# Linear attention per batch in column strips, and two result buffers in the expert stage, in a paired perceiver kernel

## The chip, the cores and the metric

The kernel runs on one NeuronCore of a Trainium2 chip. Its engines run side by side and meet only through semaphores: TensorE (PE, with its weight loads as PEld), VectorE (DVE), ScalarE (ACT), GpSimd (POOL), and SyncE (SP), which issues transfers. The metric is the device time of one launch in microseconds.

## What is computed

One layer over 128 batches of 32 queries, width 256, 16 heads of 16. All arithmetic is fp32, in part split into two fp32r terms.

```python
# cross-attention of x (128, 32, 256) to ctx (128, 257, 256): softmax over 257 keys
x = x + xattn(layernorm(x), ctx_1024, ...)
# causal linear attention inside each batch of 32 queries
q, k = elu(x @ Wq.T + bq) + 1, elu(x @ Wk.T + bk) + 1      # per head
numer = einsum('bhnd,bhnde->bhne', q, cumsum(k v^T, axis=n))
denom = einsum('bhnd,bhnd->bhn',  q, cumsum(k, axis=n))
x = x + (numer / (denom + 1e-6)) @ Wo.T + bo
# 8 experts, top 2 of them per token: W3(silu(x W1) * (x W2)), added with weights
x = x + ffn(layernorm(x), ...)
```

## The kernel before

The 4096 tokens are 32 tiles of 128 rows, four batches of 32 queries each. The first stage (about 1400 us) is a loop over tiles, `iterations`, with one `body(i)` on every engine. An iteration is cut into 16 units `u`, four per batch. In each unit TensorE works on the cross-attention of tile i (batch `b = u // 4`): `scores` and `transpose_probs` in even units, `values` in odd ones, and a part of `project` (keys and values of the next batch) in all. Between these stand, at fixed units, the pieces of two other tiles: of tile i-1 (`rest`) the end of the cross-attention and the linear attention, of tile i-2 (`late`) the output projection and the routing. So the cross-attention of one tile is paired with the linear attention of the one before. The order on each engine is the order in which the code is written; nothing is reordered.

What crosses engines in the cross-attention: `scores` (L1105) waits until ScalarE has taken the exponentials of the pair before (`exp_done`) and until GpSimd has made the batch's masked queries (`heads_done`, L573). VectorE takes the maximum (`negative_max`, L716), ScalarE the exponentials (L429), TensorE transposes (L1117), ScalarE copies (`copy_pt`, L397), TensorE multiplies with the values (L1132), and VectorE folds the result (`fold_o`, L731, L734), which the next batch's `values` waits for. In unit 0 VectorE inverts the sums (L883) after its maximum, GpSimd makes `stat_rows` from them (L619), and then the masked queries of the next batch.

The linear attention of a tile, from unit 8: `biases` (VectorE) gives `v_aug` (16 value columns and a column of ones per head) and `qk_phi`; `split_phi` (L263) spreads the queries over heads into `phi_heads`, one half on VectorE (unit 11), one on GpSimd (unit 10). TensorE then forms the scores of all 128 keys with all 128 queries, four heads at a time, in units 12 to 14 (L1281, four matmuls with 512 columns, alternately into `c_ps` and `f_ps`). `mask_scores` (VectorE, L867) multiplies each by a mask that is causal inside a batch and zero between batches, into `a_t`. `attend` (L1152) holds `a_t` of one head as weights and passes 17 columns of `v_aug`: eight heads in unit 15, eight in unit 0 of the next iteration. `merge_heads` (L757 to L761) divides in unit 1. `f_ps` also holds the next tile's queries, so the second score matmul waits for `q_out`, that is for ScalarE's copies at L411 and L412.

The second stage runs 71 expert tiles of 128 rows. Per tile TensorE transposes the rows (L1059), does two up projections (L1314), transposes the hidden rows (L1321) and projects down (L1333). VectorE weighs the result into `ye` (`copy_y`, L1027) and GpSimd adds it to `out` in HBM with an indirect transfer (`add_tile`, L686). `copy_y(t)` waits until transfer t-1 has landed (`ye_stored`), `down(t)` until `copy_y(t-1)` is done, and `add_tile(t)` for the transfer before, for `to_row` (L681) and for `ye`. The transfers go one at a time, since two could add to one row.

## Time and profile before

| | us |
|---|---|
| median of 3 runs (lowest, highest) | 1834.3 (1832.92, 1836.59) |
| the profiled execution | 1837.4 |
| its span, first to last instruction | 1835.6 |
| PE busy in the span | 1685.1 (92%) |
| DVE busy | 1078.4 (59%) |
| POOL busy | 871.7 (47%) |
| ACT busy | 844.6 (46%) |
| mean granted TensorE clock | 0.978 of full speed |

The profiled execution is one run. Its time stands 3.1 us over the median, and its span 1.8 us under its own time. Engines overlap, so busy times don't add up to the span.

### The profile page before, as it was taken

The numbers are of one execution on the slowest core, as the hardware profiler recorded it, in microseconds if no ns is written. First come the engines' busy times: TensorE is split into PE (matmuls) and PEld (weight loads), VectorE is DVE, ScalarE is ACT, GpSimd is POOL, SyncE is SP. The second block draws the span as 40 slices with busy tenths as digits, with TensorE's granted clock in tenths as the row PEclk, the third lists the DMA queues.
The fourth block names the chain that finished last, engine by engine and source line by source line (L and its number), as shares of the span: only waits on it lengthen the run. The fifth ranks groups of instructions, "written<-read, shape, count | busy, mean of one in ns | idle before, by whom it ended". The sixth has DMA issues, their size and how long they took to land. (4 is left out here: it accounts for less than half of the span.)

```text
span 1835.6 us, 48335 instructions
## 1 busy us (share of the span) xinstructions
PE 1685.1 (92%) x15066; PEld 1363.3 (74%) x15067; DVE 1078.4 (59%) x2717; ACT 844.6 (46%) x2457; POOL 871.7 (47%) x991
## 2 busy tenths in 40 slices
PE   6999999999999999999999999999995599999996
PEld 6777777777777777777777777777774488777875
DVE  2566666666666666666666666666654445545543
ACT  5555555555555555555555555555540122222221
POOL 4455555555555555555555555555542133333333
PEclk9999999999999999999999999999996799999998
DMA  4212111211111122112112112112116533232232
GB/s 129 62 55 61 57 54 55 71 54 58 59 54 57 58 62 61 54 55 60 57 54 65 61 54 63 54 54 60 57 36 210 134 52 51 47 52 49 49 52 34
DMA packets 89516, 115.87 MB, mean 63 GB/s; under 512 B 9616, under 2 KB 74640, under 8 KB 89360
## 3 DMA queue, kind: packets, MB, share of 16 engines
q1 hardware_dynamic: 70240, 84.78, 16.0%
q0 software_dynamic: 17520, 30.35, 7.5%
q10 hardware_dynamic: 1728, 0.37, 0.1%
q8 instruction: 17, 0.28, 0.1%
q14 instruction: 11, 0.09, 0.0%
HBM read 79.61 MB, written 35.86 MB: 63 GB/s over the span
## 5 line engine op out<-in xcount | busy, mean ns | idle before, releaser
L397 ACT COPY prob_t<-bank 128x512 f32<-128x512 f32 x256 | 150.3, 587 | 322.3 <-PE bank L1117 322.3
L429 ACT ACTIVATE prob<-score_ps,neg_max 128x257 f32<-128x257 f32 x512 | 239.9, 477 | 71.1 <-DVE neg_max L716 70.4
L716 DVE TENSOR_REDUCE neg_max<-score_ps 128x2 f32<-128x514 f32 x256 | 176.7, 690 | 135.7 <-PE score_ps L1105 135.6
L579 POOL TENSOR_TENSOR ctx_lo<-ctx_sb,ctx_hi 128x516 fp32r<-128x516 f32 x128 | 166.5, 1301 | 162.2 <-ACT ctx_hi L378 161.6
L1281 PE MATMUL bank<-phi_heads,qk_phi 128*128 128x512 f32 x256 | 130.6, 613 | 47.0 <-ACT q_hi L412 39.4
L723 DVE TENSOR_TENSOR k_lo<-bank,k_hi 128x258 fp32r<-128x258 f32 x256 | 107.6, 421 | 106.5 <-ACT k_hi L386 106.4
L1117 PE MATMUL bank<-ident_sb,prob 128*128 128x128 f32 x1024 | 168.5, 287 | 0.0
L263 POOL TENSOR_TENSOR phi_heads<-qk_phi,head_mask_sb 128x1024 f32<-128x1024 f32 x32 | 89.1, 2784 | 150.1 <-DVE qk_phi L914 150.1
L517 ACT CAST hid_hi<-score_ps 128x512 fp32r<-128x512 f32 x71 | 41.7, 587 | 237.2 <-PE score_ps L1321 237.2
L686 POOL DMA_INDIRECT out<-ye,to_row x71 | 111.1, 1565 | 81.3 <-DVE ye L1027 75.9
L386 ACT CAST k_hi<-bank 128x258 fp32r<-128x258 f32 x256 | 98.2, 384 | 110.3 <-PE bank L1086 110.3
L619 POOL TENSOR_TENSOR stat_rows<-inv_stat,query_eye_sb 128x1024 f32<-128x1024 f32 x32 | 61.1, 1910 | 177.7 <-DVE inv_stat L883 163.0
L1027 DVE TENSOR_SCALAR ye<-bank,row_info 128x256 f32<-128x256 f32 x71 | 34.4, 484 | 180.8 <-DMA out<-ye,to_row 180.6
L867 DVE TENSOR_TENSOR a_t<-bank,causal_sb 128x512 f32<-128x512 f32 x128 | 88.1, 688 | 81.6 <-PE bank L1281 81.6
L1117 PEld LDWEIGHTS bank<-ident_sb,prob 128*128 128x128 f32 x1024 | 107.8, 141 | 35.0 <-issue 0.2
L1086 PE MATMUL bank<-kv_hi,ctx_hi 128*128 128x256 f32 x512 | 126.9, 329 | 3.0 <-DVE k_lo L723 3.0
L1132 PEld LDWEIGHTS bank<-prob_t,v_sb 128*32 128x32 f32 x4096 | 70.8, 109 | 77.3 <-issue 65.0
L1086 PE MATMUL bank<-ctx_hi,kv_hi 128*128 128x258 f32 x512 | 127.7, 331 | 0.0
L1132 PE MATMUL bank<-prob_t,v_sb 128*32 128x64 f32 x4096 | 110.2, 225 | 18.3 <-DVE o_t L734 18.1
L388 ACT COPY v_sb<-bank 128x512 f32<-128x512 f32 x128 | 75.1, 587 | 106.9 <-PE bank L1086 106.9
L1152 PEld LDWEIGHTS bank<-v_aug,a_t 128*128 128x128 f32 x1024 | 119.8, 192 | 0.7 <-DVE a_t L867 0.6
L1152 PE MATMUL bank<-v_aug,a_t 128*128 128x17 f32 x1024 | 118.7, 258 | 0.0
(165 smaller groups left out, 4368.2 us busy)
## 6 DMA issues: line engine op xcount, KB each, us to landing
ctx_sb<-ctx_t SPq DMA_DIRECT2D x128, 257.0 KB, 3.2
phi_heads<-w_expert SPq DMA_DIRECT2D x32, 384.0 KB, 3.0
w_rest<-phi_heads SPq DMA_DIRECT2D x32, 384.0 KB, 2.3
expert_lo<-w_rest POOLq DMA_DIRECT2D x8, 1536.0 KB, 10.8
xe<-routed SPq DMA_DIRECT2D x71, 129.0 KB, 2.1
x_ln<-x SPq DMA_DIRECT2D x32, 128.0 KB, 2.4
x_res<-x SPq DMA_DIRECT2D x32, 128.0 KB, 2.8
out<-x SPq DMA_DIRECT2D x32, 128.0 KB, 1.7
```

Source lines behind the costliest of these rows:

```text
L386: nc.scalar.copy(k_hi[:, b % 2, k], bank_of[:, 0:M_EVEN]).then_inc(proj_out, 1)
L397: nc.scalar.copy(prob_t[:, v % 2], pt_ps[:].rearrange("p (g m n) -> p g m n", g=2, m=2))\
L429: nc.scalar.activation(prob[:, g], score_ps[:, half, 0:M], ACT.Exp, bias=neg_max[:, 2 * v + half:2 * v + half + 1], scale=1.0, accum_out=r ...
L579: nc.gpsimd.tensor_tensor(ctx_lo[:, b % 2], ctx_sb[:], ctx_hi[:, b % 2].bitcast(f32), ALU.subtract).then_inc(ctx_lo_out, 1)
L686: pool.indirect_dma_start(out.rearrange("t p d -> (t p) d"), bass.IndirectOffsetOnAxis(ap=to_row[:], axis=0), ye[:], None, compute_op=ALU. ...
L716: nc.vector.tensor_reduce(neg_max[:, 2 * v:2 * v + 2], score_ps[:, :, 0:M], AX, ALU.max, negate=True)\
L723: nc.vector.tensor_tensor(k_lo[:, b % 2, k], proj_ps[(b * 3 + k) % 2][:, 0:M_EVEN], k_hi[:, b % 2, k].bitcast(f32), ALU.subtract).then_inc ...
L1086: last = mm(to, held, moved, start=(s == 0), stop=(s == len(steps) - 1))
L1117: last = tr(pt_ps[:, k * P:(k + 1) * P], prob[:, v % 2 * 2 + half, m * P:(m + 1) * P], ident_sb[:])
L1132: last = mm(o_ps[32 * q:32 * q + 32, c * 2 * NQ:(c + 1) * 2 * NQ], v_sb[:, b % 2, m, c * P + 32 * q:c * P + 32 * q + 32], prob_t[:, v % 2, ...
L1152: last = mm(c_ps[:, h * (HD + 1):(h + 1) * (HD + 1)], a_t[:, h], v_aug[:, h], start=True, stop=True)
L1281: mm((c_ps, f_ps)[g2 % 2][:], qk_phi[:, C + c], phi_heads[:, c, half * JH:(half + 1) * JH].rearrange("p j n -> p (j n)"), start=True, stop ...
```

## The change

Three things change in the linear attention. First, TensorE scores each batch only with itself: for each half of the heads and each of the four batches one matmul with 32 key columns held, 256 columns passed, and 32 rows of `c_ps` written, the four batches in four column strips of the array; all eight stand in unit 12. One VectorE instruction then multiplies all heads with the mask, spreading each 32x32 block over the four batches of `a_t`. Second, `attend` holds the values, 32 columns per head (16 values, 16 ones), and passes the 128 columns of `a_t`, four heads in four strips, all 16 heads in unit 14. Third, the result has heads on partitions: ScalarE copies it out of `c_ps` in unit 15 (into `qk_min`, free by then), and TensorE transposes it back with four transposes in unit 0; `merge_heads` reads them from `f_ps`.

In the expert stage `ye` and `to_row` have two buffers each (the second `ye` is a part of `padding`), so that `copy_y(t)` waits for transfer t-2, and `add_tile` makes `to_row` ahead of the wait for the transfer before. The loops on VectorE and GpSimd take two tiles per turn.

```diff
-        v_aug = att("v_aug", [P, H, HD + 1])
+        v_aug = att("v_aug", [P, H, 2 * HD])
...
+        num_t = qk_min
...
-        ye = sb("ye", [P, D])
+        ye = [sb("ye", [P, D])[:], padding[:, 0:D]]
...
+                    if rest and u == 15:
+                        act.wait_ge(av_done, i)
+                        if not (isinstance(i, int) and i < 2):
+                            act.wait_ge(nt_done, i - 1)
+                        nc.scalar.copy(num_t[:], c_ps[:].rearrange("p (k n) -> p k n", k=G)).then_inc(num_out, 1)
...
-            def add_tile(t):
+            def add_tile(t, k):
+                pool.wait_ge(info_kept, t + 1)
+                apart(pool)
+                nc.gpsimd.tensor_copy(to_row[k][:], row_info[:, bass.ds(t, 1), 0]).then_inc(to_row_out, 1)
+                pool.wait_ge(to_row_out, t + 1)
+                pool.wait_ge(ye_out, t + 1)
                 if not first(t):
                     pool.wait_ge(ye_stored, 16 * t)
-                pool.wait_ge(info_kept, t + 1)
...
             def merge_heads(t):
-                dve.wait_ge(av_done, 2 * (t + 1))
-                ps = c_ps[:, 0:H * (HD + 1)].rearrange("p (h d) -> p h d", h=H)
+                dve.wait_ge(nt_done, t + 1)
+                ps = f_ps[:].rearrange("p (h d) -> p h d", h=H)
...
-            def mask_scores(t, g):
-                dve.wait_ge(sc2_done, t * G + g + 1)
-                src = (c_ps, f_ps)[g % 2][:].rearrange("p (j n) -> p j n", j=JH)
-                nc.vector.tensor_tensor(a_t[:, g * JH:(g + 1) * JH], src,
-                                        causal_sb[:].unsqueeze(1).broadcast_to([P, JH, P]), ALU.mult)\
+            def mask_scores(t):
+                dve.wait_ge(sc2_done, (t + 1) * C)
+                src = c_ps[:].rearrange("p (h n) -> p h n", h=H).unsqueeze(2).broadcast_to([P, H, BT, NQ])
+                msk = causal_sb[:].rearrange("p (b n) -> p b n", b=BT).unsqueeze(1).broadcast_to([P, H, BT, NQ])
+                nc.vector.tensor_tensor(a_t[:].rearrange("p h (b n) -> p h b n", b=BT), src, msk, ALU.mult)\
                     .then_inc(sc2_out, 1)
...
-                    if rest and u in (12, 13, 14):
-                        mask_scores(i - 1, u - 12)
+                    if rest and u == 13:
+                        mask_scores(i - 1)
...
-            def copy_y(t):
+            def copy_y(t, k):
                 dve.wait_ge(y_done, t + 1)
-                if not first(t):
-                    dve.wait_ge(ye_stored, 16 * t)
+                if not (isinstance(t, int) and t < 2):
+                    dve.wait_ge(ye_stored, 16 * (t - 1))
...
+            def batch_scores(t):
+                for c in range(C):
+                    pe.wait_ge((phi0_out, phi1_out)[c], t + 1)
+                    for b in range(BT):
+                        rows = slice(b * NQ, (b + 1) * NQ)
+                        last = mm(c_ps[rows, c * 2 * P:(c + 1) * 2 * P].rearrange("p (j n) -> p j n", n=NQ),
+                                  qk_phi[:, C + c, rows], phi_heads[:, c, :, rows], start=True, stop=True)
+                    last.then_inc(sc2_done, 1)
+
+            def attend(t):
+                pe.wait_ge(sc2_out, t + 1)
+                for k in range(G):
+                    for j in range(JH):
+                        h = k * JH + j
+                        last = mm(c_ps[32 * j:32 * j + 32, k * P:(k + 1) * P], v_aug[:, h], a_t[:, h],
+                                  start=True, stop=True)
                 last.then_inc(av_done, 1)
+
+            def numerators_back(r):
+                pe.wait_ge(num_out, r + 1)
...
+                for k in range(G):
+                    last = tr(f_ps[:, k * P:(k + 1) * P], num_t[:, k], ident_sb[:])
+                last.then_inc(nt_done, 1)
...
-                            if g2 == 1 and nxt:
-                                pe.wait_ge(q_out, i + 2)
...
+                    if rest and u == 12:
+                        batch_scores(t)
```

On TensorE, from the projection of unit 12 to that of unit 13 in the loop, before:

```order
L1086 MATMUL bank<-ctx_lo,kv_hi 128x258 x2
L1281 MATMUL bank<-phi_heads,qk_phi 128x512
L1142 MATMUL bank<-xn_t,w_sb 128x128 x4
L1132 MATMUL bank<-prob_t,v_sb 32x64 x8
L1086 MATMUL bank<-ctx_hi,kv_hi 128x258 x2
L1086 MATMUL bank<-ctx_hi,kv_lo 128x258 x2
L1086 MATMUL bank<-ctx_lo,kv_hi 128x258 x2
L1281 MATMUL bank<-phi_heads,qk_phi 128x512
```

and now:

```order
L1102 MATMUL bank<-ctx_lo,kv_hi 128x258 x2
L1171 MATMUL bank<-phi_heads,qk_phi 32x256 x8
L1158 MATMUL bank<-xn_t,w_sb 128x128 x4
L1148 MATMUL bank<-prob_t,v_sb 32x64 x8
L1102 MATMUL bank<-ctx_hi,kv_hi 128x258 x2
L1102 MATMUL bank<-ctx_hi,kv_lo 128x258 x2
L1102 MATMUL bank<-ctx_lo,kv_hi 128x258 x2
```

The score matmul of 512 columns ahead of the query projection has become eight of 256 columns with 32 rows out, and the one behind unit 13 is gone (so are the two of unit 14). On the same engine from unit 14 on, before (with two score matmuls, the values of unit 15 and the first half of `attend`):

```order
L1086 MATMUL bank<-kv_hi,ctx_lo 128x256 x2
L1281 MATMUL bank<-phi_heads,qk_phi 128x512 x2
L1132 MATMUL bank<-prob_t,v_sb 32x64 x8
L1086 MATMUL bank<-kv_hi,ctx_hi 128x256 x2
L1086 MATMUL bank<-kv_lo,ctx_hi 128x256 x2
L1086 MATMUL bank<-kv_hi,ctx_lo 128x256 x2
L1152 MATMUL bank<-v_aug,a_t 128x17 x8
```

and now:

```order
L1102 MATMUL bank<-kv_hi,ctx_lo 128x256 x2
L1181 MATMUL bank<-a_t,v_aug 32x128 x16
L1148 MATMUL bank<-prob_t,v_sb 32x64 x8
L1102 MATMUL bank<-kv_hi,ctx_hi 128x256 x2
L1102 MATMUL bank<-kv_lo,ctx_hi 128x256 x2
L1102 MATMUL bank<-kv_hi,ctx_lo 128x256 x2
```

`attend` (L1181, 16 matmuls with 128 columns passed) stands in one piece ahead of the values of unit 15. On VectorE from unit 12 to the loop's end, before (`neg_max` of units 12 and 14, `k_lo` of 13 and 14, four maskings):

```order
L716 TENSOR_REDUCE neg_max<-score_ps 128x2
L867 TENSOR_TENSOR a_t<-bank,causal_sb 128x512
L723 TENSOR_TENSOR k_lo<-bank,k_hi 128x258
L867 TENSOR_TENSOR a_t<-bank,causal_sb 128x512
L716 TENSOR_REDUCE neg_max<-score_ps 128x2
L731 TENSOR_SCALAR o_even<-bank,parity_sb 128x64
L734 SCALAR_TENSOR_TENSOR o_t<-bank,parity_sb,o_even 128x2x32
L723 TENSOR_TENSOR k_lo<-bank,k_hi 128x258
L867 TENSOR_TENSOR a_t<-bank,causal_sb 128x512 x2
```

and now:

```order
L726 TENSOR_REDUCE neg_max<-score_ps 128x2
L733 TENSOR_TENSOR k_lo<-bank,k_hi 128x258
L879 TENSOR_TENSOR a_t<-bank,causal_sb 128x2048
L726 TENSOR_REDUCE neg_max<-score_ps 128x2
L741 TENSOR_SCALAR o_even<-bank,parity_sb 128x64
L744 SCALAR_TENSOR_TENSOR o_t<-bank,parity_sb,o_even 128x2x32
L733 TENSOR_TENSOR k_lo<-bank,k_hi 128x258
```

One masking of 2048 elements now stands behind `k_lo` of unit 13 and ahead of the maximum of unit 14. On GpSimd, one expert tile in the loop with its waits, before:

```order
L679 REGISTER_ALU [waits ye_stored]
L681 ISA [waits info_kept]
L681 COPY to_row<-row_info 128x1
L686 DMA out<-ye,to_row 4224x256 [waits to_row_out,ye_out]
```

and now:

```order
L685 REGISTER_ALU
L687 ISA [waits info_kept]
L687 COPY to_row<-row_info 128x1
L693 REGISTER_ALU [waits ye_out,to_row_out]
L695 DMA out<-ye,to_row 4224x256 [waits ye_stored]
```

The wait for `ye_stored` has moved from ahead of the copy to the transfer itself.

## Rows read from the trace of the kernel before

**Rows 1.** Windows: engines' busy us (instructions), granted clock, DMA share, GB/s.

```profile
1000.00:1300.00 300.00, 283.30 (x2828) 229.14 (x2828) 191.18 (x490) 160.96 (x490) 161.80 (x182) 1.00 0.20 58
...
1400.00:1440.00 40.00, 13.93 (x56) 8.62 (x54) 18.17 (x80) 1.25 (x4) 9.04 (x12) 0.59 0.82 242
```

**Rows 2.** Lines by shape, 400 to 1300 us: busy us, mean ns, idle before.

```profile
L397 ACT COPY prob_t<-bank 128x512 f32<-128x512 f32 x168 | 98.6, 587 | 217.0 <-PE bank L1117 217.0
...
L867 DVE TENSOR_TENSOR a_t<-bank,causal_sb 128x512 f32<-128x512 f32 x84 | 57.8, 688 | 54.0 <-PE bank L1281 54.0
...
L263 DVE TENSOR_TENSOR phi_heads<-qk_phi,head_mask_sb 128x1024 f32<-128x1024 f32 x21 | 25.7, 1226 | 1.9
```

**Rows 3.** Timeline, TensorE, one iteration: start us, us, instructions [idle before].

```profile
1018.83 0.39 PE L1105 MATMUL score_ps<-k_hi,heads_hi 64*128 64x258 f32 x2
...
1020.60 1.02 PE L1281 MATMUL bank<-phi_heads,qk_phi 128*128 128x512 f32 x2
...
1021.45 1.05 PE L1142 MATMUL bank<-xn_t,w_sb 128*128 128x128 f32 x8
...
1025.17 1.13 PE L1281 MATMUL bank<-phi_heads,qk_phi 128*128 128x512 f32 x2 [1.39 <-ACT q_hi L412]
...
1026.23 0.39 PE L1105 MATMUL score_ps<-k_hi,heads_hi 64*128 64x258 f32 x2
...
1032.75 0.39 PE L1105 MATMUL score_ps<-k_hi,heads_hi 64*128 64x258 f32 x2
...
1034.53 1.85 PE L1152 MATMUL bank<-v_aug,a_t 128*128 128x17 f32 x16
...
1036.31 0.43 PE L1132 MATMUL bank<-prob_t,v_sb 128*32 128x64 f32 x16
...
1037.58 0.39 PE L1105 MATMUL score_ps<-k_hi,heads_hi 64*128 64x258 f32 x2
...
1038.13 0.42 PEld L1117 LDWEIGHTS bank<-ident_sb,prob 128*128 128x128 f32 x4
...
1039.65 0.43 PE L1132 MATMUL bank<-prob_t,v_sb 128*32 128x64 f32 x16
...
1042.80 0.39 PE L1105 MATMUL score_ps<-k_hi,heads_hi 64*128 64x258 f32 x2
```

**Rows 4.** Timeline, GpSimd and VectorE, the same iteration.

```profile
1018.51 2.91 POOL L263 TENSOR_TENSOR phi_heads<-qk_phi,head_mask_sb 128x1024 f32<-128x1024 f32 x1 [4.40 <-DVE qk_phi L914]
...
1022.05 0.68 DVE L716 TENSOR_REDUCE neg_max<-score_ps 128x2 f32<-128x514 f32 x1
...
1024.08 0.43 DVE L723 TENSOR_TENSOR k_lo<-bank,k_hi 128x258 fp32r<-128x258 f32 x1 [0.76 <-ACT k_hi L386]
...
1028.13 0.61 POOL L573 TENSOR_TENSOR heads_lo<-q_lo,scaled_mask_sb 128x256 fp32r<-128x256 f32 x1
...
1034.50 1.91 POOL L619 TENSOR_TENSOR stat_rows<-inv_stat,query_eye_sb 128x1024 f32<-128x1024 f32 x1 [5.75 <-DVE inv_stat L883]
...
1036.94 0.61 POOL L573 TENSOR_TENSOR heads_lo<-q_lo,scaled_mask_sb 128x256 fp32r<-128x256 f32 x1
...
1038.24 0.69 DVE L716 TENSOR_REDUCE neg_max<-score_ps 128x2 f32<-128x514 f32 x1 [0.90 <-PE score_ps L1105]
```

**Rows 5.** Chain of waits in the expert stage: start us, us, what.

```profile
1599.99 3.81 DMA out<-ye,to_row
...
1603.96 0.49 DVE ye L1027
...
1605.24 3.96 DMA out<-ye,to_row
```

**Rows 6.** The adding transfers of the expert stage (line 686): ns min/median/max, first and last start.

```profile
L686 POOL DMA_INDIRECT out<-ye,to_row x71: 1562/1562/1636, 1455.9 to 1827.9; - x71
```

**Rows 7.** Timeline, ScalarE, second and third expert tile.

```profile
1456.24 0.59 ACT L517 CAST hid_hi<-score_ps 128x512 fp32r<-128x512 f32 x1 [2.96 <-PE score_ps L1321]
...
1461.10 0.59 ACT L517 CAST hid_hi<-score_ps 128x512 fp32r<-128x512 f32 x1 [2.95 <-PE score_ps L1321]
```

More of the change, by code:

```diff
@@ L77, in perceiver @@
         padding = sb("padding", [P, ROW])
-        to_row = sb("to_row", [P, 1], i32)
+        to_row = [sb(f"to_row{k}", [P, 1], i32) for k in range(2)]
         expert_hi = sb("expert_hi", [P, E * W_EXPERT], f32r)
@@ L672, in _ @@
                 load_rest(e)
-            def add_tile(t):
+            def add_tile(t, k):
[4 more added lines that the diff above has]
+                pool.wait_ge(ye_out, t + 1)
                 if not first(t):
                     pool.wait_ge(ye_stored, 16 * t)
-                pool.wait_ge(info_kept, t + 1)
-                apart(pool)
-                nc.gpsimd.tensor_copy(to_row[:], row_info[:, bass.ds(t, 1), 0]).then_inc(to_row_out, 1)
-                pool.wait_ge(to_row_out, t + 1)
-                pool.wait_ge(ye_out, t + 1)
                 apart(pool)
                 pool.indirect_dma_start(out.rearrange("t p d -> (t p) d"),
-                                        bass.IndirectOffsetOnAxis(ap=to_row[:], axis=0), ye[:], None,
+                                        bass.IndirectOffsetOnAxis(ap=to_row[k][:], axis=0), ye[k], None,
                                         compute_op=ALU.add).then_inc(ye_stored, 16)
@@ L692, in _ @@
             pool.wait_ge(zero_in, 16 * (E + 2))
-            add_tile(0)
-            with pool.Fori(1, MOE_TILES) as t:
-                add_tile(t)
+            add_tile(0, 0)
+            with pool.Fori(0, MOE_TILES // 2) as k:
+                add_tile(2 * k + 1, 1)
+                add_tile(2 * k + 2, 0)
             pool.wait_ge(ye_stored, 16 * MOE_TILES)
@@ L925, in body @@
                         weigh(i - 2)
-                    if rest and u == 15:
-                        mask_scores(i - 1, 3)
                     if late and u == 3:
@@ L1035, in _, with tile_step @@
             hidden_rows_v(0)
-            with dve.Fori(1, MOE_TILES - 1) as t:
+            def tile_step(t, k):
                 hidden_remainder(t - 1)
@@ L1041, in _ @@
                 hidden_rows_v(t)
-                copy_y(t - 1)
+                copy_y(t - 1, k)
+            tile_step(1, 0)
+            dve.wait_ge(zero_in, 16 * (E + 2))
+            with dve.Fori(1, MOE_TILES // 2) as k:
+                tile_step(2 * k, 1)
+                tile_step(2 * k + 1, 0)
             hidden_remainder(MOE_TILES - 2)
@@ L1045, in _ @@
             hidden_rows_v(MOE_TILES - 1)
-            copy_y(MOE_TILES - 2)
+            copy_y(MOE_TILES - 2, 1)
             hidden_remainder(MOE_TILES - 1)
-            copy_y(MOE_TILES - 1)
+            copy_y(MOE_TILES - 1, 0)
         @block.tensor
@@ L1148, in _ @@
             query(0)
-            def attend(part):
-                for h in range(part * H // 2, (part + 1) * H // 2):
-                    last = mm(c_ps[:, h * (HD + 1):(h + 1) * (HD + 1)], a_t[:, h], v_aug[:, h],
-                              start=True, stop=True)
-                last.then_inc(av_done, 1)
+            def batch_scores(t):
[13 more added lines that the diff above has]
+                                  start=True, stop=True)
+                last.then_inc(av_done, 1)
+            def numerators_back(r):
+                pe.wait_ge(num_out, r + 1)
+                if isinstance(r, int) and r + 2 >= TILES:
+                    pe.wait_ge(rank_step, 4 * r)
+                    pe.wait_ge(v2_out, r + 1)
+                else:
+                    pe.wait_ge(q_out, r + 3)
+                for k in range(G):
+                    last = tr(f_ps[:, k * P:(k + 1) * P], num_t[:, k], ident_sb[:])
+                last.then_inc(nt_done, 1)
             pe.wait_ge(kv_lo_out, 1)
@@ L1191, in body @@
                             project(i + 1, 0, g)
-                    if rest and u == 15:
-                        pe.wait_ge(sc2_out, t * G + 3)
-                        attend(0)
+                    if rest and u == 14:
+                        attend(t)
                     if late and u == 0:
-                        pe.wait_ge(sc2_out, r * G + 4)
-                        attend(1)
+                        numerators_back(r)
                     if late and u == 2:
@@ L1210, in body @@
                         pe.wait_ge(stats_done, t + 1)
+                        if not (isinstance(i, int) and i < 2):
+                            pe.wait_ge(num_out, t)
                         for c in range(C):
@@ L1265, in body @@
                         transposed(f_ps, xn1, xt_done[0])
-                    if rest and u in (12, 13, 14):
-                        for g2 in ((0,), (1,), (2, 3))[u - 12]:
-                            if g2 % 2 == 0:
-                                pe.wait_ge((phi0_out, phi1_out)[g2 // 2], t + 1)
-                            if g2 == 0:
-                                pe.wait_ge(v2_out, t + 1)
-                            if g2 >= 2:
-                                pe.wait_ge(sc2_out, t * G + g2 - 1)
-                            if g2 == 1 and nxt:
-                                pe.wait_ge(q_out, i + 2)
-                            if g2 == 1 and late and not nxt:
-                                pe.wait_ge(rank_step, 4 * r + 2)
-                            c, half = g2 // 2, g2 % 2
-                            mm((c_ps, f_ps)[g2 % 2][:], qk_phi[:, C + c],
-                               phi_heads[:, c, half * JH:(half + 1) * JH].rearrange("p j n -> p (j n)"),
-                               start=True, stop=True).then_inc(sc2_done, 1)
+                    if rest and u == 12:
+                        batch_scores(t)
                     if nxt and u == 12:
```

13 lines of the change are left out of this document (7 added, 6 removed).

## The prediction

> **What bounds the kernel now.** I read the busy times first, then the windows by stage, then one loop iteration of the timeline in full, and last the chain of waits of the expert stage. In the first stage TensorE is busy 283.30 of 300 us at full granted clock, VectorE 191.18, the others less [rows 1]. That makes TensorE the bound to first order, but a busy TensorE says little on what a removed matmul is worth, since the units between it pass through other engines. So I cut the iteration at the starts of `scores`: unit 12 at 1018.83, unit 14 at 1026.23, unit 0 at 1032.75, unit 2 at 1037.58, unit 4 at 1042.80 [rows 3], and ask at each what was waited for. All the changed work lies between unit 12 and unit 2. The four steps are 7.40, 6.52, 4.83 and 5.22 us; the other units of the iteration are not touched. In the expert stage the chain of waits goes round through the adding transfer: transfer 3.81 us, then `ye` on VectorE 0.49, then the next transfer, 5.25 from start to start [rows 5]. Over the stage it is (1827.9 - 1455.9) / 70 = 5.31 us per tile [rows 6].
>
> **Unit 12 to unit 14, now 7.40.** Removed: the first score matmul (1020.60 to 1021.45, 0.85), and the second, which starts at 1025.17 after 1.39 idle for the query copies and ends with `scores` at 1026.23 (1.06) [rows 3]. That is 3.30, or 3.5 with the weight load that waits as well. Added: eight matmuls of 256 columns with 32 columns held. A full-width matmul of 512 columns takes about 0.85 in its two passes, so one of 256 takes 0.43, and eight 3.4 if they run one after another. The nearest row is `values` (L1132): 16 instructions of 64 columns in four strips, all within 0.43 us [rows 3]. One by one they would take 16 x 64/512 x 0.43 = 0.86. The 0.43 also holds the latency of the last one: the two passes at 1020.60 span 1.02 though the next work starts after 0.85, so 0.17. That leaves 0.26 for 0.86 of passes, with start and end in it: the four strips overlap. I take 3.4/4 = 0.86 for both halves together, and 0.1 for start and end. Bounds: 0.86 and 3.4. The second half needs GpSimd's part of `phi_heads`, which ends at 1018.51 + 2.91 = 1021.42 [rows 4], while the first half is through at about 1021.05. TensorE idles 0.45 there; before, unit 14 was the first to need it. The query projection then starts at 1022.05 in place of 1021.45, 0.6 later, and `scores` of unit 14 comes at 1026.23 - 1.06 - 1.5 + 0.6 = 1024.25. The exponentials it needs belong to the maximum of 1022.05 [rows 4] and are done at about 1023.7. Step: 5.4, gain 2.0.
>
> By the Trainium skill (TensorEngine Tiling (Array Packing), Key Properties) a change of tiling mode drains TensorE, which speaks against bursts of narrow matmuls between wide ones. The burst of 16 at 1036.31 had such a change at either end and is over within 0.43 us [rows 3], so the trace leaves no more than 0.2 us for both. By the rule the two new bursts would cost up to 0.4 us an iteration, 12 us in all; by the row half of that, which is the 0.1 at each end above.
>
> **Unit 14 to unit 0, now 6.52.** Two score matmuls and the first half of `attend` go. But the masking becomes one instruction. 512 elements take 688 ns [rows 2]; a multiplication by a spread operand of 1024 takes 1226 [rows 2], so 1.05 ns per further element, and 2048 take 1226 + 1024 x 1.05 = 2.30 us. It reads one operand from PSUM as the 688 ns row does; its access pattern has one more level, which no row shows, and I give that nothing (bound above: twice the price). It stands behind `k_lo` of unit 13, which waits for ScalarE and starts at 1024.08 [rows 4] on a path that the change leaves alone. So it runs from about 1024.45 to 1026.75. TensorE, with `scores`, transposes and projection done at about 1025.9, waits until 1026.85 for it, and `attend` (32 passes of 128 columns in four strips, 0.86, and 0.1) ends at 1027.8. The maximum of unit 14 now queues behind the masking, at 1026.65, and behind that the fold that `values` of unit 15 waits for. From the start of a maximum to that of such `values` it takes 1039.65 - 1038.24 = 1.41 [rows 3, 4]. So `values` starts at 1028.06, and with its 0.36 and the projection's 0.71 `scores` of unit 0 comes at 1029.15. It also needs the masked queries of GpSimd, which are ready at 1028.13 + 0.61 = 1028.74 [rows 4]; these hang on the query copies, which stay where they were. Step: 4.9, gain 1.6. The stall of the query copies is thus replaced by one behind the masking, and 0.4 us behind it lies the next, GpSimd's.
>
> **Unit 0 to unit 2, now 4.83.** The second half of `attend` goes (1034.53 to 1036.31, 1.78) and four transposes come, 0.42 as in 1038.13 [rows 3]. I count no gain here. `scores` of unit 2 opens a batch and waits for GpSimd: `stat_rows` runs 1034.50 to 1036.41 after waiting 5.75 us for VectorE's inversion, the masked queries until 1036.94 + 0.61 = 1037.55, and `scores` starts at 1037.58 [rows 3, 4]. That inversion stands behind the maximum of unit 0, so the whole chain starts with `scores` of unit 0 and keeps its 4.83 us, whatever TensorE does. ScalarE's copy out of `c_ps` (0.59 for 128x512 [rows 2]) and the transposes lie under it: the copy can end at about 1030.5, TensorE reaches the transposes at 1030.8, and the merge on VectorE is over before the maximum of unit 2. Without that cover the copy would cost its 0.59 and the transposes 0.42.
>
> **Unit 2 to unit 4** keeps its 5.22. Sum per iteration: 2.0 + 1.6 = 3.6 us. There are 31 passes in which another tile's cross-attention runs beside; the last attention, behind the loop, I take as no gain. 31 x 3.6 = 112 us.
>
> **Expert stage.** With two buffers `ye` (0.49) leaves the chain, and the copy of the row numbers was not its latest part. The chain becomes 5.31 - 0.49 = 4.82 us per tile. The other limit is TensorE: between the second and third tile, before transfers held anything up, `hid_hi` starts at 1456.24 and 1461.10, 4.86 us apart [rows 7]. The two limits nearly meet, so I take 4.88 with a little jitter: 70 x (5.31 - 4.88) = 30 us. Bounds: 5.31 (no gain) and 4.86 (32 us).
>
> **Sum.** 112 + 30 = 142. The profiled execution took 1837.4, so 1695; it stood 3 us above the median of the runs, so I forecast 1692. A kernel like this can be told from no change at about 0.2%, 4 us.
>
> **Rivals.**
> - *All that TensorE gets rid of is gained.* Removed 3.5 + 1.7 + 1.8 + 1.8 (unit 12 and 13, the two score matmuls of unit 14, both halves of `attend`), added 0.96 + 0.96 + 0.42: 6.5 us per iteration, 200 us, with the experts 1604. It needs masking, fold and GpSimd's chain to be hidden, and rows 4 shows the last one releasing `scores` already. 6 in 100.
> - *The masking costs more than its 2.30 us,* through its pattern or since GpSimd is at work beside it; each us is one us per iteration, also through the fold. With 1.5 us more the time is 1692 + 46 = 1738. Against it: both price rows have spread operands too. 13 in 100.
> - *The expert chain keeps its length,* the overhead between landing and next start (5.25 - 3.81 - 0.49 = 0.95 [rows 5]) growing by what was hidden under `ye`. At 5.15 per tile the gain is 11 and the time 1711. 13 in 100.
> - *The clock falls.* TensorE's busy share goes from 0.94 to about 0.88. At 13.93 of 40 us busy the granted clock was 0.59 [rows 1]; at 0.94 it was full. A stretch of 3 us an iteration at half speed gives 1692 + 93/2 = 1738. 3 in 100.
> - *The strips don't overlap.* Then the scores take 3.4 and `attend` 32 passes of 128 columns 3.4 us. In unit 12 the idle 0.45 goes and 2.0 come, in unit 14 `attend` runs from 1027.9 to 1031.4 in place of 1027.8: `scores` of unit 0 at 1032.5, nearly as now. The loop gains 0.3 us an iteration, and the time is about 1795. The row of `values` speaks against it. 2 in 100.
> - *Slower: the masking runs at a quarter of the rate,* 4.2 ns an element for its spread PSUM operand, 8.6 us in place of 2.3. Everything behind it shifts by 6.3, an iteration gets 2.7 us longer: 84 us lost, 30 gained, 1888. It decides from 2.3 + 3.6 + 30/31 = 6.9 us on, three times the price. Both price rows run at about 1.05 ns with spread operands. 2 in 100.
>
> The Trainium skill (TensorE: Matmul & The Clock Gate, Packing small matmuls) gives 2.38 for three column strips of 512 columns, some 3 for four; by it each burst would take 1.15 us in place of 0.86, 0.3 more in unit 12 and hidden behind the fold in unit 15: an estimate of 9 us more, inside the range.
>
> **How the numbers follow.** The forecast has 60 in 100; its own range is 1678 to 1712, from 4.0 to 3.1 us per iteration with some jitter of the experts. The range for 8 in 10 reaches to the dear masking and the long expert chain, 1668 to 1735. Faster by over 0.2% is every case but the last; for what I have not seen I leave as much again: 0.95, within 0.2% 0.02, slower 0.03.
>
> **What would show it.** Right: the 2048-element masking at about 2.3 us; bursts L1171 and L1181 of about 1 us each; steps between `scores` of about 5.4, 4.9, 4.8, 5.2; `scores` of unit 2 still released by GpSimd; idle TensorE ahead of `attend`; expert tiles 4.9 us apart with VectorE no longer waiting for the transfer. Wrong: a shorter step from unit 0 to 2, a masking over 3 us, passes of one strip following one another, or `ye` still ended by the transfer.

## The result, and the profile after

The changed kernel takes 1654.87 us (median of 4 runs, 1654.41 to 1655.96) where the kernel before takes 1834.28 (4 runs). The ratio is 0.9022, 95% interval 0.9006 to 0.9037. The forecast was 1692 with a range from 1668: 142 us of gain were foretold, 179 came. The profiled execution has a span of 1652.6 us against 1835.6, so 183.0 us have to be placed.

First the windows of the changed kernel, loop and expert stage. The columns are as in [rows 1]: the length, the busy us of PE, PEld, DVE, ACT and POOL with their instructions, the granted clock, the DMA share, GB/s.

```profile
900.00:1200.00 300.00, 286.64 (x3281) 232.01 (x3281) 208.99 (x526) 184.81 (x558) 180.85 (x202) 1.00 0.21 66
1304.00:1640.00 336.00, 335.62 (x2072) 292.21 (x2070) 196.92 (x414) 100.80 (x207) 121.77 (x138) 1.00 0.35 54
```

TensorE's busy share in the loop did not fall to 0.88; it rose from 283.30 to 286.64 of 300 us. In the expert stage nothing but TensorE is left as the bound.

Next the timeline of one iteration, TensorE alone, to be held against [rows 3]. `scores` has become L1121, `batch_scores` is L1171, `attend` L1181, the transposes L1194.

```profile
913.63 0.39 PE L1121 MATMUL score_ps<-k_hi,heads_hi 64*128 64x258 f32 x2
...
915.49 1.43 PE L1171 MATMUL bank<-phi_heads,qk_phi 128*32 128x256 f32 x16
...
916.84 1.16 PE L1158 MATMUL bank<-xn_t,w_sb 128*128 128x128 f32 x8
...
919.21 0.39 PE L1121 MATMUL score_ps<-k_hi,heads_hi 64*128 64x258 f32 x2
...
921.56 1.08 PE L1181 MATMUL bank<-a_t,v_aug 128*32 128x128 f32 x32 [0.42 <-DVE a_t L879]
...
922.76 0.43 PE L1148 MATMUL bank<-prob_t,v_sb 128*32 128x64 f32 x16
...
924.03 0.40 PE L1121 MATMUL score_ps<-k_hi,heads_hi 64*128 64x258 f32 x2
...
925.81 0.60 PE L1194 MATMUL bank<-ident_sb,qk_min 128*128 128x128 f32 x4
...
926.34 0.43 PE L1148 MATMUL bank<-prob_t,v_sb 128*32 128x64 f32 x16
...
927.62 0.39 PE L1121 MATMUL score_ps<-k_hi,heads_hi 64*128 64x258 f32 x2
```

And VectorE and GpSimd in the same iteration, against [rows 4].

```profile
918.88 0.43 DVE L733 TENSOR_TENSOR k_lo<-bank,k_hi 128x258 fp32r<-128x258 f32 x1 [1.35 <-ACT k_hi L390]
...
919.22 2.28 DVE L879 TENSOR_TENSOR a_t<-bank,causal_sb 128x2048 f32<-128x2048 f32 x1
...
921.42 0.68 DVE L726 TENSOR_REDUCE neg_max<-score_ps 128x2 f32<-128x514 f32 x1
...
922.96 0.61 POOL L582 TENSOR_TENSOR heads_lo<-q_lo,scaled_mask_sb 128x256 fp32r<-128x256 f32 x1
...
925.78 1.91 POOL L628 TENSOR_TENSOR stat_rows<-inv_stat,query_eye_sb 128x1024 f32<-128x1024 f32 x1 [2.21 <-DVE inv_stat L894]
...
928.23 0.61 POOL L582 TENSOR_TENSOR heads_lo<-q_lo,scaled_mask_sb 128x256 fp32r<-128x256 f32 x1
```

Look at the last row. GpSimd's `heads_lo` ends at 928.84, and `scores` of unit 2 started at 927.62 without it. Before, the two stood 0.03 us apart (1037.55 and 1037.58), which the prediction took for a wait. It was none. A batch has four units, and `scores` stands in the even ones: unit 0 takes the first half of the heads, unit 2 the second half of the same batch, with masked queries that unit 0 had waited for already. The `heads_lo` at 1036.94 was for the batch that opens at unit 4. What the code makes `scores` of unit 2 wait for is ScalarE's exponentials of the pair before, and these were done 2.0 us ahead of its start before and 0.7 us ahead of it now.

The steps from `scores` to `scores`, read off the whole trace (medians over the iterations; the forecast in the third column):

| step | before | forecast | after | gain |
|---|---|---|---|---|
| unit 12 to 14 | 7.40 | 5.4 | 5.58 | 1.82 |
| unit 14 to 0 | 6.52 | 4.9 | 4.82 | 1.70 |
| unit 0 to 2 | 4.83 | 4.83 | 3.58 | 1.25 |
| unit 2 to 4 | 5.21 | 5.22 | 5.22 | 0 |
| whole iteration | 42.90 | 39.3 | 38.12 | 4.77 |

Of the 183.0 us, 143.4 stand ahead of the last `scores` of the loop (1367.07 before, 1223.64 now). That is a little under 31 x 4.77 = 148, since the last pass, which has no queries of a next tile, gains nothing up to there. The first adding transfer comes 150.6 us earlier, so 7.2 more lie between the two: 3.1 at the end of the last pass, 1.0 in the attention of the last tile, and 3.3 between these two, in work that the change left alone and that ran at a granted clock of 0.58 before and of 0.74 now (0.2 are lost again behind). The remaining 32 is the expert stage, first its transfers, against [rows 6], then a piece of the chain of waits (start us, us, what).

```profile
L695 POOL DMA_INDIRECT out<-ye,to_row x36: 1562/1562/1635, 1305.3 to 1645.1; - x36
L695 POOL DMA_INDIRECT out<-padding,to_row x35: 1562/1562/1599, 1310.6 to 1640.6; - x35
```

```profile
1407.38 0.44 PE score_ps L1344 x4
1407.82 1.41 PE bank L1337 x6
1409.23 0.22 PE score_ps L1075 x2
1409.45 1.41 PE bank L1356 x12
1410.87 1.38 PE bank L1337 x6
1412.24 0.44 PE score_ps L1344 x4
```

The period is (1645.1 - 1305.3) / 70 = 4.854 us, down from 5.314, and it is TensorE's: the chain has no transfer in it (1407.38 to 1412.24 is one tile, 4.86), where [rows 5] went round through the transfers.

### The profile page after: what moved, and what is told of

It is laid out like the page before. It is cut to its first block and busy times, and to the rows that moved or that the text cites. A ratio compares the mean times of both kernels' runs of the same rounds, so it can differ in the third digit from the quotient of the medians.

```text
span 1652.6 us, 48792 instructions
## 1 busy us (share of the span) xinstructions
PE 1527.4 (92%) x15450; PEld 1255.7 (76%) x15451; DVE 1068.2 (65%) x2621; ACT 862.3 (52%) x2489; POOL 872.4 (53%) x991
## 5 line engine op out<-in xcount | busy, mean ns | idle before, releaser
L1028 DVE TENSOR_TENSOR hid_lo<-score_ps,hid_hi 128x512 fp32r<-128x512 f32 x71 | 49.1, 692 | 126.4 <-ACT hid_hi L526 126.4
L695 POOL DMA_INDIRECT out<-ye,to_row x36 | 56.3, 1565 | 121.7 <-DVE ye L1036 83.4
L695 POOL DMA_INDIRECT out<-padding,to_row x35 | 54.7, 1564 | 107.3 <-DVE padding L1036 87.5
L1102 PE MATMUL bank<-ctx_hi,kv_lo 128*128 128x258 f32 x512 | 103.1, 283 | 0.0
L1102 PE MATMUL bank<-ctx_lo,kv_hi 128*128 128x258 f32 x512 | 103.1, 283 | 0.0
L433 ACT ACTIVATION_READ_ACCUMULATOR prob<-score_ps,neg_max 128x1 f32 x512 | 103.0, 201 | 0.0
L1102 PE MATMUL bank<-kv_lo,ctx_hi 128*128 128x256 f32 x512 | 102.7, 282 | 0.0
```

What stands on the lines that cost most here:

```text
L433: nc.scalar.activation(prob[:, g], score_ps[:, half, 0:M], ACT.Exp, bias=neg_max[:, 2 * v + half:2 * v + half + 1], scale=1.0, accum_out=r ...
L695: pool.indirect_dma_start(out.rearrange("t p d -> (t p) d"), bass.IndirectOffsetOnAxis(ap=to_row[k][:], axis=0), ye[k], None, compute_op=A ...
L1102: last = mm(to, held, moved, start=(s == 0), stop=(s == len(steps) - 1))
```

## The experiments

The changed kernel was taken apart first, then the step that failed was tested, then the costs of which the gain is made.

**Each half alone.** e1 is the changed kernel with the expert stage of before, e2 the kernel before with the expert stage of the changed one.

```diff
 e1: the linear attention as changed
-        ye = [sb("ye", [P, D])[:], padding[:, 0:D]]
-        to_row = [sb(f"to_row{k}", [P, 1], i32) for k in range(2)]
+        ye = sb("ye", [P, D])
+        to_row = sb("to_row", [P, 1], i32)
...
 e2: the same the other way, in the kernel before
...
```

> The change to the linear attention alone, with one ye and one to_row as before. If the two parts of the change are independent, it takes what the changed kernel takes plus the 32 us that its expert stage gained: 1687 us, and the expert tiles are 5.3 us apart again. If the parts meet somewhere (buffers, transfers), it differs from that by more than 4 us.

> The two result buffers in the expert stage alone, linear attention as before. Independent parts: 1834 - 32 = 1802 us, tiles 4.86 us apart, no difference ahead of the expert stage. Rival: the gain of the stage needs the new kernel's earlier state and is smaller here.

e1: 1685.08 us, ratio 0.9174 (0.9141 to 0.9207). e2: 1802.39, 0.9819 (0.9783 to 0.9855). The gains are 149 and 32 (27 to 40 by its interval), 181 together, where both in one kernel gave 179. So the two parts don't touch each other as far as this shows, and the miss is in the attention: 149 where 112 had been forecast.

**Does GpSimd set the step from unit 0 to 2?** `stat_rows` is done twice, in the kernel before (e3) and in the changed one (e8). It costs GpSimd 1.9 us more just where the prediction saw the chain.

```diff
+                        nc.gpsimd.tensor_tensor(stat_rows[:].rearrange("p g w n -> p (g w) n"), src, eye, ALU.mult)\
+                            .then_inc(doubled, 1)
+                        pool.wait_ge(doubled, i)
                         nc.gpsimd.tensor_tensor(stat_rows[:].rearrange("p g w n -> p (g w) n"), src, eye,
                                                 ALU.mult).then_inc(stats_done, 1)
```

> The kernel before, with the GpSimd instruction that makes stat_rows done twice (the second run writes the same values), so that everything GpSimd does behind it in unit 0 and 1 comes about 2.1 us later. As the prediction had it, scores of unit 2 wait for the masked queries behind it: the step from unit 0 to unit 2 grows from 4.83 to 6.9 us and the time by 31 x 2.1 = 65 us. Rival: scores of unit 2 are the second half of the heads of the same batch, need no new masked queries, and start when TensorE gets to them: the step stays 4.83, the masked queries are needed only at unit 4, where 3 us of slack take up the 2.1, and the time stays within 4 us of 1834.

> The changed kernel with stat_rows done twice, 2.1 us more on GpSimd in unit 0. The masked queries of the next batch were ready 4.0 us before scores of unit 4 in the changed kernel, so the time stays within 4 us of 1655, and the step from unit 0 to 2 at 3.58. The prediction's theory wants that step 2.1 us longer, 1720 us.

e3: 1834.75 us, ratio 0.9999 (0.9984 to 1.0014), the step still 4.84. e8: 1660.56, 0.906 (0.9043 to 0.9077). The step from unit 0 to 2 stays 3.58 there too; what e8 loses, 5.7 where under 4 was expected, stands one batch later, where unit 4 to 6 goes from 4.41 to 4.56 (31 x 0.15 = 5). There GpSimd's part of a layer norm, behind `stat_rows` in its queue, ends 0.15 later, and so do TensorE's transposes of its result start. The prediction's reason falls in both kernels.

**Does TensorE set it?** In e11 the four transposes ahead of `scores` of unit 2 are done twice.

```diff
                 for k in range(G):
                     last = tr(f_ps[:, k * P:(k + 1) * P], num_t[:, k], ident_sb[:])
+                for k in range(G):
+                    last = tr(f_ps[:, k * P:(k + 1) * P], num_t[:, k], ident_sb[:])
                 last.then_inc(nt_done, 1)
```

> The changed kernel with the four transposes of the numerators (ahead of the scores of unit 2) done twice, the second over the first; nothing else is touched. Theory: the step from the scores of unit 0 to those of unit 2 is TensorE's own queue, 3.58 us now, and what is put into it counts in full: 0.53 us in each of the 31 iterations behind the first and once behind the loop, so 3.58 becomes 4.11, about 17 us on 1655, some 1672. Rival (the prediction's reason, a wait for GpSimd ahead of these scores that hides what TensorE does): the step keeps 3.58 and the time stays at 1655.

e11: 1667.3 us, ratio 0.9098 (0.9084 to 0.9111), 12.4 more than the changed kernel. The step goes from 3.58 to 4.01. The two sets stand in TensorE's timeline like this:

```profile
935.33 0.60 PE L1194 MATMUL bank<-ident_sb,qk_min 128*128 128x128 f32 x4
935.77 0.60 PE L1196 MATMUL bank<-ident_sb,qk_min 128*128 128x128 f32 x4
```

From start to start it is 0.44 us, and 0.43 turn up in the step. The span of 0.60 in a row is longer, and so are the 0.53 to the next work that my expectation used. What follows there is the narrow `values`, and 0.09 are added where narrow work follows wide in unit 12 too (projection to first score matmul 0.24 before, 0.33 now). What TensorE does between these two `scores` counts one for one, as TensorE's own queue demands and GpSimd's chain forbids.

**Scores by batch, `attend` as before.** e4 is the changed kernel with the score matmuls and the one masking, but `attend` in its old form and place, without copy and transposes; its expert stage is the changed one.

```diff
-                    if rest and u == 14:
-                        attend(t)
+                    if rest and u == 15:
+                        pe.wait_ge(sc2_out, t + 1)
+                        attend(0)
                     if late and u == 0:
-                        numerators_back(r)
+                        attend(1)
...
-                        last = mm(c_ps[32 * j:32 * j + 32, k * P:(k + 1) * P], v_aug[:, h], a_t[:, h],
+                    last = mm(c_ps[:, h * (HD + 1):(h + 1) * (HD + 1)], a_t[:, h], v_aug[:, h],
```

> The changed kernel with its scores by batch and its one masking, but with attend as before: a_t held, 17 columns of v_aug passed, eight heads in unit 15 and eight in unit 0, no copy and no transposes back. If TensorE alone sets the steps from unit 14 on: 12 to 14 stays at 5.6, 14 to 0 is 0.8 longer than 4.8 (half an attend of 1.8 in place of 1.0), 0 to 2 is 4.83 again; about 2.0 us more per iteration than the changed kernel, 1655 + 63 = 1718 us. If GpSimd's chain set the step from unit 0, that step would be no longer than the changed kernel's 3.6: about 1680 us.

e4: 1801.22 us, ratio 0.985 (0.9775 to 0.9925), far from what I expected. Its four runs lie wide apart, 1788.63 to 1824.82, with mean granted clocks of 0.955 down to 0.932, so only the steps of the profiled run, the fastest, are read here. Two rows of TensorE's timeline in an iteration at full clock show why:

```profile
1020.77 0.43 PE L1143 MATMUL bank<-prob_t,v_sb 128*32 128x64 f32 x16 [1.63 <-DVE o_t L739]
...
1021.95 1.85 PE L1173 MATMUL bank<-v_aug,a_t 128*128 128x17 f32 x16
```

The masking makes the maximum and the fold late, so TensorE stands 1.63 us ahead of the `values` of unit 15, and the old `attend` comes behind that wait instead of filling it. The step from unit 14 to 0 keeps its 6.52, that from 0 to 2 its 4.84; only unit 12 to 14 gains (5.59). In the changed kernel `attend` stands in unit 14, in the very gap that the masking opens. In nine iterations in a row the granted clock fell as well (0.84 in the window from 444 to 488 us), and they took 42.5 to 46.6 us in place of 41.07, 35 us together.

**The masking.** e5 puts it one unit earlier, at unit 12; e6 does it twice in its place.

```diff
 e5
+                    if rest and u == 12:
+                        mask_scores(i - 1)
...
-                    if rest and u == 13:
-                        mask_scores(i - 1)
 e6
+                nc.vector.tensor_tensor(a_t[:].rearrange("p h (b n) -> p h b n", b=BT), src, msk, ALU.mult)\
+                    .then_inc(doubled, 1)
+                dve.wait_ge(doubled, t + 1)
                 nc.vector.tensor_tensor(a_t[:].rearrange("p h (b n) -> p h b n", b=BT), src, msk, ALU.mult)\
                     .then_inc(sc2_out, 1)
```

> The changed kernel with its one masking moved up on VectorE, from behind k_lo of unit 13 to behind the maximum of unit 12. In the changed kernel it starts 1.3 us after that maximum ends. If masking and what queues behind it set the step from unit 14 to unit 0, attend and values of unit 15 come earlier until GpSimd's masked queries hold scores of unit 0: at most 0.4 us less than 4.82, 13 us in all: 1642 us. Rival: k_lo, now behind the masking, comes at 6.5 us after scores of unit 12 in place of 5.3 and holds up the projection of unit 14, and nothing is gained: 1655 us.

> The changed kernel with the masking done twice (same values, the second waits for the first): 2.4 us more on VectorE per iteration. If masking and fold set the step from unit 14 to unit 0, it grows from 4.82 to 7.2 us, and the time by 31 x 2.4 = 74 to 1729 us. If TensorE's own work sets the step as it does the others, it grows by less than 2 us: under 1710.

e5: 1650.96 us (5 runs), ratio 0.9007 (0.8991 to 0.9023), 3.9 below the changed kernel. `a_t` is ready 1.3 us before TensorE asks for it, the 0.42 idle is gone, and yet the step from unit 14 to 0 only falls from 4.82 to 4.70: 31 x 0.12 = 4 us. The next wait is the one that the prediction put 0.4 us further on:

```profile
921.38 0.61 POOL L582 TENSOR_TENSOR heads_lo<-q_lo,scaled_mask_sb 128x256 fp32r<-128x256 f32 x1
...
922.37 0.39 PE L1121 MATMUL score_ps<-k_hi,heads_hi 64*128 64x258 f32 x2 [0.68 <-ACT v_sb L392]
```

TensorE stands 0.68 us ahead of `scores` of unit 0, which open a batch and do wait for GpSimd's masked queries. These are ready 9.94 us behind `scores` of unit 12, in e5 as in the changed kernel, and `scores` start 0.33 us behind them (0.47 in the changed kernel). The row names ScalarE's `v_sb`, but in the changed kernel the same `scores` start before that copy ends.

e6: 1773.45 us, 0.9668 (0.964 to 0.9696), 119 more than the changed kernel for 2.28 us of VectorE an iteration (71 us). Its timeline and its windows around one `attend` (L1185; the last number but two of a window is the granted clock):

```profile
500.73 2.29 DVE L883 TENSOR_TENSOR a_t<-bank,causal_sb 128x2048 f32<-128x2048 f32 x1
...
503.07 1.91 PE L1185 MATMUL bank<-a_t,v_aug 128*32 128x128 f32 x32 [2.76 <-DVE a_t L883]
```

```profile
499.00:502.90 3.90, 1.32 (x12) 1.11 (x10) 3.87 (x2) 0.97 (x3) 3.56 (x5) 1.00 0.26 63
503.00:506.00 3.00, 2.92 (x51) 2.73 (x52) 1.43 (x5) 1.22 (x5) 0.00 (x0) 0.53 0.48 176
506.00:510.00 4.00, 4.00 (x45) 3.48 (x45) 0.93 (x3) 2.96 (x9) 1.46 (x1) 0.93 0.00 0
```

TensorE stands idle for 2.76 us, and the 3 us that follow run at a granted clock of 0.53, close to its lower level, 1.2 of 2.4 GHz. The burst takes 1.91 in place of 1.08. In the one iteration whose clock stayed at 1.00 (830 to 842 us) the step from unit 14 to 0 is 7.16, 4.82 + 2.34, and the median is 8.39: 1.2 us an iteration are the clock, and 0.4 more in the next step. So the masking's extra 2.3 counts in full and the clock adds some 1.6.

**The strips.** e7 has `attend` go through all heads of a strip before the next strip.

```diff
-                for k in range(G):
-                    for j in range(JH):
+                for j in range(JH):
+                    for k in range(G):
```

> The changed kernel with attend's 16 matmuls in another order: the four heads of one strip one after another, then the next strip. Same instructions, same data. If strips overlap only where neighbours in the queue lie in different strips, the burst grows from 1.0 to about 3.4 us and runs past the fold that values of unit 15 wait for: step 14 to 0 up from 4.82 by about 2.1 us, 1655 + 65 = 1720 us. If TensorE sorts its queue by itself, nothing changes.

e7: 1688.62 us, ratio 0.9212 (0.9193 to 0.9231), 34 more. The lines of the two kernels from 1000 to 1200 us, five iterations each (busy us, mean ns | idle), the changed kernel first:

```profile
L1181 PE MATMUL bank<-a_t,v_aug 128*32 128x128 f32 x160 | 5.4, 276 | 2.1 <-DVE a_t L879 2.1
```

```profile
L1181 PE MATMUL bank<-a_t,v_aug 128*32 128x128 f32 x160 | 12.3, 276 | 2.2 <-DVE a_t L879 2.2
```

The burst takes 1.08 us when the strips take turns and 2.46 when they don't, a factor of 2.3 from the order alone. The expectation had 3.4 us and a loss of 65. Even strip by strip a pass of 128 columns takes 0.077 us and not the 0.106 taken from full-width rows; why, no run shows. The step grows by 1.05 only, not by 1.38, since part of the burst lies under a wait. From the start of `attend` to the next projection it is 1.23 us in e5, where nothing is waited for, 1.56 in the changed kernel, where `values` wait for the fold, and 2.61 in e7: 1.38 over e5, of which 0.33 are hidden.

**The two buffers of the expert stage.** e9 is the changed kernel with one `to_row`, copied behind the wait for the transfer before, as it was; e10 has two `to_row` and one `ye`.

```diff
 e9
-                nc.gpsimd.tensor_copy(to_row[k][:], row_info[:, bass.ds(t, 1), 0]).then_inc(to_row_out, 1)
...
                 if not first(t):
                     pool.wait_ge(ye_stored, 16 * t)
+                nc.gpsimd.tensor_copy(to_row[:], row_info[:, bass.ds(t, 1), 0]).then_inc(to_row_out, 1)
...
 e10
-        ye = [sb("ye", [P, D])[:], padding[:, 0:D]]
+        ye = sb("ye", [P, D])
...
-                    dve.wait_ge(ye_stored, 16 * (t - 1))
...
+                    dve.wait_ge(ye_stored, 16 * t)
...
```

> The changed kernel with two ye, but one to_row, copied behind the wait for the transfer before, as it was before the change. As the prediction had it, ye was the latest part of the chain and its 0.49 goes: 4.8 us at most, so TensorE's 4.86 stays the period and the time 1655 us. Rival: landing to next start goes through the copy of the row numbers just as long (in the kernel before, from the landing at 1603.80 to the start at 1605.24, 1.44 us by either way), the chain stays 5.2 us and the time is 1655 + 70 x 0.35 = 1680 us.

> The changed kernel with two to_row, copied ahead of the wait, but one ye: VectorE waits for the transfer before ye, the next transfer for ye. By both theories the chain keeps the 0.49 of ye and stays at 5.3 us per tile: 1655 + 32 = 1687 us. If the copy of the row numbers alone had been the latest part, it would be under 5.0: at most 1665 us.

e9: 1678.78 us, ratio 0.9149 (0.9134 to 0.9165), which is the rival's number. e10: 1705.54, 0.93 (0.9285 to 0.9316), 18 more than expected, and 20 more than e1, which has one buffer of each. One turn of the chain of waits, first e9 (POOLq is GpSimd's sequencer, and `issue` time in which it waited for nothing that the profile shows):

```profile
1507.88 3.81 DMA out<-padding,to_row
...
1512.00 0.19 POOL to_row L689
...
1512.26 0.54 issue
1512.86 0.05 POOLq L702
1512.91 0.11 issue
1513.02 4.01 DMA out<-ye,to_row
```

and e10:

```profile
1511.95 4.06 DMA out<-ye,to_row
...
1516.16 0.49 DVE ye L1036
...
1516.84 0.53 issue
1517.44 0.05 POOLq L703
1517.50 0.11 issue
1517.60 4.00 DMA out<-ye,to_row
```

Both copies stand side by side between the landing and the next start: take `ye` out, and `to_row` holds the period at 5.21 us; take `to_row` out, and `ye` holds it at 5.60. Only with both gone does the chain fall under TensorE's 4.86. The prediction had "the copy of the row numbers was not its latest part", which is true and not enough, since it was next. How long the chain is by itself shows where the changed kernel catches up after a late transfer: starts 4.54 to 4.74 us apart. e10 is 0.29 above the 5.31 of before. Of that, 0.16 is in GpSimd's queue: 0.95 lies between the end of `ye` and the start of the transfer where it was 0.79, as the wait for `ye` now stands ahead of the one for the transfer and 0.19 us pass before the `issue` of 0.53 begins, where it was 0.03. The rest is in the transfers, whose median is 4.0 us where it was 3.8, and why I can't say.

**A better version.** e12 starts from e5 and puts the query projection between the two halves of `batch_scores`, so that GpSimd's half of `phi_heads` is no longer waited for.

```diff
                     if rest and u == 12:
-                        batch_scores(t)
+                        batch_scores(t, (0,))
                     if nxt and u == 12:
                         query(i + 1)
+                    if rest and u == 12:
+                        batch_scores(t, (1,))
```

> The kernel with the mask at unit 12 (1651.0), with TensorE's query of the next pair (1.16 us) put between the two halves of the batch's scores instead of behind them. The second half waits 0.15 us for GpSimd's phi_heads in each iteration now. If that wait is all that stands there, it goes and 31 x 0.15 = 4.7 us are gained: 1646. Rival: the mask starts about 1.0 us later and the remainder of k behind it on VectorE with it; then the scores of unit 14 or the weighting by the values wait for it, the 0.15 us is given back and up to 0.6 us an iteration more is lost: 1651 to 1670.

e12: 1650.79 us (5 runs), ratio 0.9006 (0.8994 to 0.9019), the same as e5. The step from unit 12 to 14 falls by 0.36 to 5.22, and the next grows by 0.34 to 5.04; TensorE now idles ahead of the projection of unit 14:

```profile
913.64 0.64 PE L1171 MATMUL bank<-phi_heads,qk_phi 128*32 128x256 f32 x8
...
917.02 0.51 PE L1102 MATMUL bank<-kv_hi,ctx_hi 128*128 128x256 f32 x2 [0.47 <-DVE k_lo L733]
917.93 1.08 PE L1181 MATMUL bank<-a_t,v_aug 128*32 128x128 f32 x32
```

The masking starts later and `k_lo` behind it on VectorE is late: the wait has moved, as the rival said. Behind it stands the same wait as in e5: GpSimd's masked queries are ready 9.93 us behind `scores` of unit 12 here too, and `scores` of unit 0 follow them by 0.32. From unit 12 to unit 0 both kernels take 10.3 us, so moving work on TensorE alone had nothing to gain there. e5 and e12 are the fastest kernels of this study, by 4 us.

## Why the prediction was wrong

- **The step that failed: "I count no gain here. `scores` of unit 2 opens a batch and waits for GpSimd".** It opens none; unit 4 does. The row at 1037.58 [rows 3] has no idle time before it, and that is the evidence to go by: a TensorE that hadn't stood still had lost nothing to a wait. An end on another engine 0.03 us earlier was a coincidence. The real step is TensorE's queue: 1.78 of `attend` out, 0.53 of transposes in, 1.25 gained, 31 x 1.25 = 39 us. e3 and e8 take GpSimd out of the step, e11 puts TensorE in. With 39 us added, the forecast of 1692 would have been 1653.
- **Unit 12 to 14, forecast 5.4, measured 5.58.** Up to the query projection it was right to 0.01 us (3.22 foretold, 3.21 measured), by errors that cancel: the burst starts 1.86 behind `scores` where 1.77 was foretold, and lasts 1.35 to the projection where it was 1.45. In that, the matmuls take 1.2 in place of 1.0, and the wait for `phi_heads` 0.15 in place of 0.45. The rest took 2.37 for 2.20, of which 0.10 is the query projection (1.09 to the next work, 0.99 before).
- **Unit 14 to 0, forecast 4.9, measured 4.82.** The mechanism is the one foretold: masking 2281 ns for 2.30 us, TensorE idle ahead of `attend` (0.42 for 0.95), maximum and fold behind it, `attend` to `values` 1.20 for 1.21. e6 shows the masking on the path with its full length. e5 shows the limit of that: GpSimd's masked queries come next, as foretold, only 0.1 us further on and not 0.4. The 1.41 from a maximum to `values` was read off a row without idle time before it (1039.65 [rows 3]), the same mistake as in unit 2. The true chain takes 1.34 (921.42 to 922.76), so here it cost nothing, by luck.
- **Behind the 31 passes, forecast 0, measured 3** (150.6 less 31 x 4.77). The attention of the last tile gains 1.0 of it. What else there is comes from the granted clock (3.3) and from the first and the last pass, which gain less than the median one.
- **Experts, forecast 30, measured 32.** TensorE at 4.854 per tile for 4.88. What e9 and e10 add is that the second `to_row` was needed for it as much as the second `ye`.
- **The rivals.** "All that TensorE gets rid of is gained" had 6 in 100 and was nearest in kind, with its size off. By the windows TensorE is busy 283.30/300 x 42.90 = 40.5 us of an iteration before and 286.64/300 x 38.12 = 36.4 now: 4.1 us of work less, and 4.77 gained, the rest being idle time that went. The rival's 6.5 had counted the 1.39 of idle and the latencies as work. "The clock falls" did not come: the longest idle time around the changed work is 0.42, and the clock stayed at 1.00. It did fall behind the stops of 2.76 in e6 and behind some of 1.63 in e4. "The strips don't overlap" fell by the factor of 2.3 in e7. "The expert chain keeps its length" and the two rivals of a dear masking fell with 4.854 us per tile and 2281 ns.

The Trainium skill (TensorE: Matmul & The Clock Gate, Packing small matmuls) gives 2.38 for three column strips, from which I had estimated 1.15 us a burst against the 0.86 of four full strips. As a span, `attend` takes 1.08, near that estimate. As a price it takes 0.90 from its start to that of `values` (e5, nothing waited for), near the row. The scores cost about 1.2 in two pieces, which the wait for `phi_heads` parts, and 0.89 in one piece in the last pass (1221.12 to 1222.01). So the trace agrees with the row where a burst runs through. On the change of tiling mode, which by the Trainium skill (TensorEngine Tiling (Array Packing), Key Properties) drains TensorE, the trace lies nearer the rule than the 0.1 a burst that my sum had: the first burst starts 0.09 us later behind `scores` than the full-width matmul did, and the query projection behind it takes 0.10 more, 0.19 together. `attend` pays at its start alone, since `values` behind it are narrow too.

## What to carry to other kernels

Before a stall is blamed on another engine, look for idle time on the one that is said to wait; where there is none, its own queue sets the step, and what leaves the queue is gained in full until the next wait comes first (here 0.1 us further on in unit 0, as e5 and e12 found). Read in the code which wait stands ahead of the instruction, and for which iteration, since ends that fall together within 0.03 us prove nothing. A chain between two transfers can have two equal links side by side, and buffering one of them shows a part of the gain (e9: 6 us of 30 over e1) or a loss (e10: 20 us).

## What the runs showed of the hardware

- Four column strips overlap far better when consecutive matmuls go to different strips: 32 passes of 128 columns span 1.08 us taking turns, 2.46 strip by strip.
- The granted clock falls inside a busy loop too. In e6, after 2.76 us without a matmul, it went from 1.00 to 0.53 over the next 3 us and was back at 1.00 from 507 us on, and this in nearly every iteration, with TensorE busy 91% of the time. With stops of 1.63 us (the profiled run of e4) it fell in nine of 31 iterations, and why in these I can't say. With the 1.39 of the kernel before [rows 1, 3], and with 0.42, it stayed at 1.00 in the loop.
- A TensorE row's span is not its price. The four transposes span 0.60 us, stand 0.53 ahead of the next kind of work, and cost 0.44 when more of the same follows. `attend` spans 1.08 and costs 0.90.
- A spread operand in PSUM with one more level of access pattern runs at the same rate as the simpler ones: 2048 elements in 2281 ns, 1.03 ns for each beyond the 1024 of [rows 2].
